# Four reorderings around the waits of a two-layer gated cross-attention and expert kernel

**Profile.** How to read it: one execution, slowest core, us unless ns; L and a number is a source line. 1 busy time by engine, 2 the same in 40 slices (tenths; PEclk the granted TensorE clock), 3 DMA queues, 4 the chain that set the end, 5 groups by cost and what they waited for, 6 DMA issues and landing times.

```text
span 825.7 us, 16186 instructions
## 1 busy us (share of the span) xinstructions
PE 789.1 (96%) x5509; PEld 680.7 (82%) x5510; DVE 358.6 (43%) x937; ACT 333.0 (40%) x885; POOL 394.2 (48%) x482
## 2 busy tenths in 40 slices
PE   5999997899999999999997989999999999999997
PEld 5889986799999999999996878998676777777775
DVE  4487888363111111111113788876583222222227
ACT  2456664453333333333332345666442322333331
POOL 5601213776777777777742201111105666667610
PEclk9999999799999999999998999999999999999999
DMA  7901105566777777777745920100101122222228
GB/s 226 348 11 49 50 21 198 142 191 175 210 209 210 208 209 206 200 188 193 203 92 161 363 66 27 40 27 21 46 13 40 59 65 64 64 64 64 72 79 277
DMA packets 60134, 106.35 MB, mean 129 GB/s; under 512 B 9293, under 2 KB 49824, under 8 KB 55080
## 3 DMA queue, kind: packets, MB, share of 16 engines
q0 software_dynamic: 21312, 66.55, 29.8%
q1 hardware_dynamic: 38039, 38.79, 14.5%
q10 hardware_dynamic: 720, 0.17, 0.1%
HBM read 86.82 MB, written 18.67 MB: 128 GB/s over the span
## 4 chain that ended last, share of the span: by engine, by line
PE 85%; DVE 6%; DMA 5%; issue 2%; ACT 1%; SPq 0%; POOL 0%; DVEq 0%; POOLq 0%; ACTq 0%
PE PS L1883 17%; PE PS L1892 16%; PE PS L1967 14%; PE PS L1986 7%; PE PS L1714 7%; PE PS L1696 4%; PE PS L1737 4%; PE PS L1617 3%; PE PS L1668 3%; PE PS L1977 2%; PE PS L1593 1%; DMA arena<-parts 1%; PE PS L1958 1%; DMA X<-in_x_dram 1%; PE PS L1872 1%
## 5 line engine op out<-in xcount | busy, mean ns | idle before, releaser
L823 ACT ACTIVATE arena<-PS,arena 128x128 f32<-128x128 f32 x312 | 88.9, 368 | 176.1 <-PE PS L1883 176.1
L1883 PEld LDWEIGHTS PS<-arena,W 128*128 128x128 f32 x1248 | 146.8, 193 | 4.5 <-ACT arena L811 2.4
L1967 PE MATMUL PS<-W 128*128 (+1 forms) x440 | 148.6, 460 | 0.9 <-ACT W L851 0.9
L1883 PE MATMUL PS<-arena,W 128*128 128x128 f32 x1248 | 147.5, 277 | 1.9 <-ACT arena L811 1.7
L1892 PE MATMUL PS<-W,arena 128*128 x624 | 141.2, 379 | 0.7 <-DVE arena L1459 0.7
L1892 PEld LDWEIGHTS PS<-W,arena 128*128 128x128 f32 x624 | 115.9, 191 | 15.2 <-issue 1.1
L434 POOL TENSOR_SCALAR small<-small 128x1 f32<-128x1 f32 (+1 forms) x48 | 10.5, 219 | 207.2 <-DVE small L1080 174.5
L1459 DVE TENSOR_TENSOR arena<-PS,AW 128x256 f32<-128x256 f32 x39 | 16.6, 425 | 210.1 <-PE PS L1892 194.6
L1967 PEld LDWEIGHTS PS<-W 128*128 128x128 f32 x440 | 78.7, 190 | 28.2 <-ACT W L851 1.4
L457 POOL DMA_INDIRECT share<-shares,row_of x78 | 73.8, 946 | 25.6 <-issue 23.1
L1986 PE MATMUL PS<-W 128*128 (+1 forms) x330 | 80.7, 380 | 0.7 <-ACT W L860 0.6
(11 more groups left out here) (297 smaller groups left out, 1123.5 us busy)
## 6 DMA issues: line engine op xcount, KB each, us to landing
W<-in_L_ffn_w_dram SPq DMA_DIRECT2D x8, 1024.0 KB, 11.7
rows<-XN SPq DMA_DIRECT2D x32, 128.0 KB, 1.7
arena<-parts SPq DMA_DIRECT2D x16, 256.0 KB, 3.9
W<-in_L_ffn_w_gate_dram SPq DMA_DIRECT2D x8, 352.0 KB, 7.1
W<-in_L_ffn_w_up_dram SPq DMA_DIRECT2D x8, 352.0 KB, 7.5
X<-in_x_dram SPq DMA_DIRECT2D x4, 512.0 KB, 9.9
sums<-X SPq DMA_DIRECT2D x4, 512.0 KB, 3.0
X<-sums SPq DMA_DIRECT2D x4, 512.0 KB, 6.0
```

The costliest lines, as they stand in the source:

```text
L823: last = nc.scalar.activation(FB["HT"][:, u, 4 * s + c], PS[:, 2 * u + s, c * P:(c + 1) * P], ACT.Gelu, bias=BC[:, u, 4 * s + c:4 * s + c ...
L1883: last = nc.tensor.matmul(PS[:, 2 * u + s, c * P:(c + 1) * P], W1S[q][:, k, (4 * s + c) * P:(4 * s + c + 1) * P], FB["XT"][:, u, k], start ...
L1967: last = nc.tensor.matmul(PS[:, 2 * u + s, 0:F1], FS["XT"][:, u, k], W1a[:, bass.ds(ex * WG1 + (s * KC + k) * F1, F1)], start=k == 0, stop ...
```

**Starting point.**

- median of 3 runs: 829.33 us (826.23 to 830.07)
- profiled execution, its own time: 827.61 us
- its span in the trace: 825.7 us
- TensorE busy (PE): 789.1 us, 96%
- VectorE busy (DVE): 358.6 us, 43%
- ScalarE busy (ACT): 333.0 us, 40%
- GpSimd busy (POOL): 394.2 us, 48%
- chain that ended last, share of PE: 85%
- mean granted TensorE clock: 0.987

**Task.**

```python
def _L0_xattn_ref(q, kv, W_qkv, W_proj, b_proj):       # 16 heads of 16
    kv_qkv = (kv @ W_qkv).reshape(B, N_kv, 3, H, hd)
    k = jnp.transpose(kv_qkv[:, :, 1], (0, 2, 1, 3))
    v = jnp.transpose(kv_qkv[:, :, 2], (0, 2, 1, 3))
    ...
    attn = jax.nn.softmax(attn, axis=-1)
    x = jnp.einsum('bhqk,bhkd->bhqd', attn, v)
    ...
    return x @ W_proj + b_proj

def _L0_ffn_ref(x, gate_w, w1, b1, w2, b2):            # 8 experts, top 2, F = 1024
    ...
    h = jax.nn.gelu(jnp.einsum('td,edf->etf', xf, w1) + b1[:, None, :], approximate=False)
    y = jnp.einsum('etf,efd->etd', h, w2) + b2[:, None, :]
    ...

def _L1_xattn_ref(q, kv, Wq, Wkv, Wc):                 # one key and value head, rows picked by argmax
    qp = jnp.einsum('bld,ed->ble', q, Wq)
    scores = jnp.einsum('bld,bmd->blm', qp, kv)
    idx = jnp.argmax(scores, axis=-1)
    mem = jnp.take_along_axis(kv, idx[..., None], axis=1)
    mkv = jnp.einsum('bld,ed->ble', mem, Wkv)
    ...

# _L1_ffn_ref: 8 experts, top 2, I = 352, silu(g) * u, and one shared expert

    x = x + jnp.tanh(g_xattn[0]) * _L0_xattn_ref(_layernorm(x, axis=-1), ctx_1024, ...)
    x = x + jnp.tanh(g_ffn[0]) * _L0_ffn_ref(_layernorm(x, axis=-1), ...)
    x = x + jnp.tanh(g_xattn[1]) * _L1_xattn_ref(_layernorm(x, axis=-1), ctx_1024, ...)
    x = x + jnp.tanh(g_ffn[1]) * _L1_ffn_ref(_layernorm(x, axis=-1), ...)
```

**Modification.** Five edits, each a move of instructions or of buffers.

- The Tanh of the gates and the scaling of the projection's bias move on ScalarE from ahead of the first repeated context to the third pair; on TensorE the first layer's values of batch 0 come ahead of the second pair instead of behind it.
- The dummy Gelu that loads the table moves to the end of ScalarE's turn for the last tile of the first layer's attention.
- In the second layer batch 1's values are computed behind the first scores, in banks 6 and 5 instead of 7 and 1. ScalarE keeps them behind the first exponents; TensorE's wait for that moves to the first tile's second group of transposes. Batch 1's repeated context moves to another part of the arena.
- Eight products on the identity matrix stand ahead of the wait for the context, and four ahead of the wait for the copied context.

```diff
@@ -58,6 +58,7 @@
 GA = NG // 2
 FIRST = -(-(HALF_T * P * TOPK - NE * (P - 1)) // P)
 HEAD = 12
+WARM = 8
 ORDER1 = ([("shared", t) for t in range(EARLY)] + [("routed", j) for j in range(NS)]
           + [("shared", t) for t in range(EARLY, NT)])
 LATE = EARLY + NS
@@ -261,7 +262,7 @@
         ctx_raw = ctx_at[0:NK].rearrange("p (b d) -> p b d", b=NB)
         Xt = X[:, :].rearrange("p (t d) -> p t d", t=NT)
         V_full = ctx_at
-        CR_late = arena[:, 0:2 * HK].rearrange("p (k n) -> p k n", k=KC)
+        CR_late = arena[:, 2 * HK:4 * HK].rearrange("p (k n) -> p k n", k=KC)
         xtile = x.rearrange("b (t p) d -> p (b t) d", p=P)
         otile = out.rearrange("b (t p) d -> p (b t) d", p=P)
         W1S = [W[:, at * W0E:(at + 1) * W0E].rearrange("p (k n) -> p k n", k=KC) for at in (2, 3, 0, 1)]
@@ -652,7 +653,7 @@
 
 
             if L and b:
-                return 7, 1
+                return 6, 5
             if b:
                 return (6 if f else 7), 5
             return (2 if f else 0), 1
@@ -700,19 +701,24 @@
             def keep_values():
 
                 act.wait_ge(a["v_ready"], 2)
-                nc.scalar.activation(V_full, PS[:, 7], ACT.Copy)
+                nc.scalar.activation(V_full, PS[:, 6], ACT.Copy)
                 rows = ROWS[JT - 1]
-                nc.scalar.activation(V_part[0:rows], PS[0:rows, 1, 2 * P:3 * P], ACT.Copy).then_inc(a["v_kept"], 1)
+                nc.scalar.activation(V_part[0:rows], PS[0:rows, 5, 2 * P:3 * P], ACT.Copy).then_inc(a["v_kept"], 1)
 
             repeat_context(0)
             if L:
                 repeat_context(1)
-                keep_values()
             for p in range(NPAIR + 1):
                 if p < NPAIR:
                     keep_x_t(p)
                 if p:
                     keep_q(p - 1)
+                if L == 0 and p == 2:
+                    act.wait_ge(U["gates_loaded"], 48)
+                    nc.scalar.activation(TG[:], TG[:], ACT.Tanh).then_inc(U["bproj_ready"], 1)
+                    act.wait_ge(U["bproj_ready"], 1)
+                    nc.scalar.activation(bproj[:], bproj[:], ACT.Copy, scale=TG[:, 0:1]
+                                         ).then_inc(U["bproj_ready"], 1)
                 if L == 0 and p == 3:
                     repeat_context(1)
 
@@ -784,8 +790,12 @@
                 if i < NT:
                     exponents(i, 0)
                     exponents(i, 1)
+                    if L and i == 0:
+                        keep_values()
                 if i >= 7 and i % 4 == 3:
                     keep_logits(i // 4 - 1)
+                if L == 0 and i == NT - 1:
+                    nc.scalar.activation(mark[:, 2:3], onec[:], ACT.Gelu)
 
             def weigh():
 
@@ -838,7 +848,6 @@
             keep_turned(NT + 1)
             normalise(NT - 2)
             keep_turned(NT + 2)
-            nc.scalar.activation(mark[:, 2:3], onec[:], ACT.Gelu)
             keep_xt(0, 0)
             normalise(NT - 1)
             over_quads(act, step_gelu)
@@ -904,10 +913,6 @@
             nc.scalar.activation(b1t[:].rearrange("p (e c) -> p c e", e=NE),
                                  PS[:, 1, 0:NE * FC0].rearrange("p (c e) -> p c e", e=NE),
                                  ACT.Copy).then_inc(U["ctx_copied"], 1)
-            act.wait_ge(U["gates_loaded"], 48)
-            nc.scalar.activation(TG[:], TG[:], ACT.Tanh).then_inc(U["bproj_ready"], 1)
-            act.wait_ge(U["bproj_ready"], 1)
-            nc.scalar.activation(bproj[:], bproj[:], ACT.Copy, scale=TG[:, 0:1]).then_inc(U["bproj_ready"], 1)
             act_experts0(act, *act_attention(act, 0))
 
             act.wait_ge(U["w1_t"], 1)
@@ -1599,8 +1604,6 @@
             def turn(p):
 
                 pe.wait_ge(a["ln_done"], p + 1)
-                if L and p == 1:
-                    pe.wait_ge(a["v_kept"], 1)
                 reach(pe, a["x_t_copied"], p - 1)
                 for q in range(2):
                     for k in range(KC):
@@ -1683,8 +1686,11 @@
 
                 pe.wait_ge(a["exp_done"], 2 * i + (1 if n == 0 else 2))
                 reach(pe, a["p_copied"], 3 * i + n - 1)
-                if L == 0 and i == 0 and n == 1:
-                    pe.wait_ge(a["v_built"], 4)
+                if i == 0 and n == 1:
+                    if L:
+                        pe.wait_ge(a["v_kept"], 1)
+                    else:
+                        pe.wait_ge(a["v_built"], 4)
                 if n == 0:
 
                     reach(pe, U["lg_set"], L * NBATCH + min((i + 1) // 4 - 1, NBATCH - 1))
@@ -1789,11 +1795,10 @@
             keys()
             if L:
                 values(0)
-                values(1)
             for p in range(NPAIR + 2):
                 if p < NPAIR:
                     turn(p)
-                if L == 0 and p == 1:
+                if L == 0 and p == 0:
                     values(0)
                 if 1 <= p <= NPAIR:
                     queries(p - 1)
@@ -1805,7 +1810,7 @@
             for i in range(NT + 1):
                 if i < NT:
                     scores(i)
-                if L == 0 and i == 0:
+                if i == 0:
                     values(1)
                 if 1 <= i <= NT:
                     turn_p(i - 1, 0)
@@ -2027,8 +2032,10 @@
 
         @block.tensor
         def _(pe):
+            pe.wait_ge(U["consts_set"], 1)
+            for _ in range(WARM):
+                nc.tensor.matmul(PS[:, 3, 0:P], ident[:], ident[:], start=True, stop=True)
             pe.wait_ge(U["ctx_loaded"], 16)
-            pe.wait_ge(U["consts_set"], 1)
             for b in range(NB):
                 for k in range(KC):
                     last = nc.tensor.transpose(PS[:, 0, (k * NB + b) * NK:(k * NB + b + 1) * NK],
@@ -2038,6 +2045,8 @@
             for c in range(FC0):
                 last = nc.tensor.transpose(PS[:, 1, c * NE:(c + 1) * NE], b1f[:, c * P:(c + 1) * P], ident[0:NE, 0:NE])
             last.then_inc(U["ctx_t"], 1)
+            for _ in range(WARM // 2):
+                nc.tensor.matmul(PS[:, 3, 0:P], ident[:], ident[:], start=True, stop=True)
             pe.wait_ge(U["ctx_copied"], 1)
             pe.wait_ge(U["attn_w_loaded"], 16)
             pe_experts0(pe, *pe_attention(pe, 0))
```

**Effect.** New time over old: 0.9946, so faster.

The kernel after takes 824.17 us in the median of 8 runs (821.73 to 825.12), against 829.00 us (826.23 to 830.07) for 8 runs of the kernel before, three of which stand in the table ahead: a ratio of 0.9946, 95% interval 0.9935 to 0.9956. (The ratio is estimated from all the runs and isn't quite the quotient of the two medians.) In a second session, the same kernel gave 0.9954 (0.9939 to 0.9969). By these ratios that is 3.8 to 4.5 us, a little more than the 3.7 us forecast and inside the range. The profiled execution took 825.12 us, with a span of 823.3 us, so this pair of spans (825.7 and 823.3) differs by less than the medians do. Part of that is one wait near the end. In this trace VectorE waits 1.70 us for a transfer, the multiplication behind it is late, and TensorE waits 2.28 us for that; the same wait is 0.48 us in the trace of before, and there is none in a second trace of after.

What follows compares the result with a forecast made beforehand. TensorE was taken to bound the kernel nearly everywhere, so only its waits could give time. Start 2.0, Gelu's table 1.7 and second layer 0 sum to 3.7 us: 829.3 to 825.6 us, range 822.5 to 829.5.

Steps and rivals of the forecast that it cites:

- The start, forecast 2.0 us: First layer's start: earlier context and values ahead of the second pair fill TensorE's 1.69 us wait, gaining 2.0 us.
- the products at 0: Start of the kernel: the warm-up products may delay the keys a little or save a little, counted as 0.
- The step that missed: First layer's start: the values, taken as 7 us long, start near 12.0 and fill the hole.
- Tanh on ScalarE in the third pair: First layer's start: Tanh and the scaling, moved later on ScalarE, should fit in its idle time.
- Gelu's table, forecast 1.7 us: First experts: table load moved from ahead of the releasing copy, 1.4 us plus 0.3 from a shorter half-clock stretch.
- The further 0.3 for a shorter half-clock stretch: First experts: less TensorE idleness may shorten the half-clock stretch, gaining 0.3 us more.
- The second layer, forecast 0: Second layer: moving half the values behind the first scores has gains and losses that sum to 0.
- one term was too small: Second layer: a 2.8 us hole, then transposes and queries at half clock, about 1 us lost.
- 0.5 us gained at the first pair: Second layer's start: halving the values computed while the inputs come gains 0.5 us at most.
- about 1 us won back at the first scores: Second layer: the moved half (3.5 us) fills the 3.29 us wait, 484 to 488 goes to full clock, about 1 us back.
- The way to end slower: Second layer: half clock through several queries and a delayed first softmax cost 5 to 6 us: 831; over 0.5% slower 0.04.
- The chances: Whole kernel: faster by over 0.5% 0.40, within 0.5% 0.56, slower by over 0.5% 0.04.

**Why the prediction was right, and where a step of it was not.**

**The main cause.** The time went from 829.0 to 824.2 us (forecast: 825.6). The start of the kernel made the largest part: with its edits alone the kernel took 825.80 us against 827.68, a ratio of 0.9977 (0.9959 to 0.9994), that is 1.9 us. Gelu's table, moved on top of that, made most of the rest (the whole took 823.91 us in the same session), and the second layer's edit gave nothing that can be told from chance. In the traces, the start got shorter by about 2.4 us and the passage to the first experts by about 1.4 us, both where idle stretches of TensorE were closed. That closing the stretch at the start is by itself what saves the time isn't shown (see what stays open). The marks of eleven traces:

- Start. The last query product of the first layer ended at 38.19, 36.62 and 36.52 us in the three traces that have the old start (the kernel before twice, and that kernel with Gelu's load moved alone), and between 34.31 and 35.13 us in the five with all of the new start: means 37.11 and 34.72, a difference of 2.4 us.
- First experts. From the inversion of the routing to the second layer's first transposes it took 299.41 to 301.03 us in five traces with Gelu's load in its old place (mean 300.05), and 298.22 to 299.06 in six with the new one (mean 298.67): 1.4 us.
- Second layer. From its first transposes to its third scores it took 49.90 us in the mean of six traces with the old order, 49.65 in five with the new one: 0.25 us.

- Behind that. From the third scores to the end it took 336.5 us in the mean of the five with the new order in the second layer, 336.0 in the six with the old one: 0.5 us lost. Much of it is the one late transfer near the end of the first trace of after, where TensorE waits 2.28 us; this wait lies between 0 and 2.28 us in the eleven traces, and they don't show that an edit causes it.

The first three sum to about 4.0 us, all four to about 3.5; measured were ratios of 0.9946 and 0.9954 in two sessions, that is 4.5 and 3.8 us.

**The start, forecast 2.0 us, was nearly right in size and wrong in its make-up.** The forecast was that the values would start near 12.0 us, last 7 us and fill the hole of 1.69 us. In the kernel after they started at 13.56, not at 12.0, because the twelve products delay the keys from 8.73 to 10.89 us; the forecast had put the products at 0, a term without rows behind it. And the values lasted 4.61 us, not 7.09. In the traces the hole does double harm: it costs its own 1.2 to 1.7 us, and behind it the products run on at half pace for some time. With the hole, the values took 7.09, 5.97 and 5.81 us in three traces; in all eight traces without it, however it was closed, 4.61 to 4.82 us. With four empty products put into the hole and no work moved, the values took 4.61 us and the last query product came at 35.15 us. The step that missed is the length of the values: it was read from a row without asking at what pace the row ran. Between 14 and 16 us TensorE ran 20 instructions after and 11 before. That the late start and the short values together gave the 2 us that were forecast is luck.

The start has a floor that the forecast didn't name. In the two traces where TensorE reached full pace soonest (values from 11.04 and 11.15 us, 2.4 to 2.5 us ahead of the trace of after), the last query product came only 0.7 to 0.8 us sooner, at 34.46 and 34.31 us: TensorE waited 1.06 us for the fourth pair of normalised tokens, since VectorE was busy almost without a break from 14.8 us until it had them, at about 21.5 us.

The Trainium skill, page "TensorE: Matmul & The Clock Gate", part 1 on the clock gate, says that the number of slow products at a start varies from run to run of the same kernel. The two traces of the unchanged kernel, with values of 7.09 and 5.97 us, agree.

**The twelve products were not needed for the clock.** Without them, but with the values in the new order, the values took 4.82 us and the last query product ended at 34.42 us. With them, but the old order, it ended at 35.02 us. Either closes the hole. In two of the six traces with the products TensorE ran at full pace from about 7 and 8 us, sooner than without them, but the floor above took most of that back. By time, the kernel after without the products had a ratio of 0.9971 (0.9955 to 0.9986), which overlaps both measurements of the whole; whether they help at all is open.

**Tanh on ScalarE in the third pair was right to be put at nothing.** It runs at 23.04 us with the scaling, 0.7 us together, and TensorE goes on without a wait.

**Gelu's table, forecast 1.7 us, gave about 1.4.** The wait ahead of the first expert products went from 1.74 to 0.47 us, 1.27 us of the 1.4 forecast. The further 0.3 for a shorter half-clock stretch did not show in the first pair of traces: the first 16 instructions of the expert products took 3.78 us in after against 3.46 before, so the stretch from the inversion to the second layer went down by 0.63 us only (299.41 to 298.78). The mean over all traces is larger, since the moment at which the clock comes back also moves. By time, moving Gelu's table as the only edit gave 1.0002 (0.9987 to 1.0016), which does not show a gain. With the new start in place a gain shows: the whole took 1.9 us less than the start's edits alone (823.91 and 825.80 us, one session), and the kernel after with the load back at the experts had a ratio of 0.9965 (0.9950 to 0.9980), 1.0 us more than the kernel with start and Gelu's load moved and the second layer left as it was (825.01 and 824.06 us, one session), though the intervals of these last two overlap. In the trace with Gelu's table moved alone the clock fell to 0.50 between 128 and 133 us, and the stretch up to the inversion of the routing took 1.3 us more. The Trainium skill, page "ScalarE: Activation LUTs", section "What ACT_TABLE_LOAD costs", gives a load about 1283 ns and a drain of about 1380 ns beside it. The load here is 1.28 us, in agreement; a drain doesn't show, as the load started at 148.06 and the call behind it at 149.36.

**The second layer, forecast 0, was right in its sum, and one term was too small.** The forecast was 0.5 us gained at the first pair, about 1 us lost in queries behind a hole, about 1 us won back at the first scores. Measured from the layer's first transposes: the first pair's came 0.43 us sooner (11.68 to 11.25), the third pair's 1.31 us later (15.92 to 17.23), and from the first scores to the third it took 9.25 us instead of 10.28. So the hole (2.95 us, forecast 2.8) and the half clock behind it cost 1.7 us and not 1, and in this pair of traces the third scores came 0.2 us later; over all traces they came 0.25 us sooner, which can't be told from 0. With the second layer put back into the old order, the kernel took 824.06 us, ratio 0.9953 (0.9933 to 0.9973): the same as the whole.

**The way to end slower did not happen.** Half clock behind the hole lasted for two pairs' transposes (1.11 us each instead of 0.60) and one pair's queries (3.56 us instead of 1.89), and not for several pairs' queries; and keeping the values (copies of 0.58 and 0.27 us on ScalarE from 481.68) made no wait of TensorE that the trace shows.

**The chances.** 0.56 was given to within 0.5% and 0.40 to faster by more; the measured 0.54% lies just across. With the forecast of 3.7 us at 0.45%, that could hardly be told apart.

**What stays open.** With only the hole filled, the kernel's total was that of before (0.9998, 0.9985 to 1.0012), though its trace had gained 3.04 us at the start. That trace lost it between 126 and 132 us, where the clock is at half behind a wait of 1.74 us that other kernels have too without a fall of the clock. Two of eleven traces show such a fall (cost 3.0 and 1.3 us), both of kernels without the new start. That the new start makes the fall rare would explain it, but the timed runs don't bear it out: averaged over the span and over twelve runs each, the granted clock was 0.984 with the hole filled and 0.984 with the start's edits alone, and yet the former took 827.72 us and the latter 825.80, in one session and with nearly the same end of the start in their traces (35.15 and 34.97 us). So the faster values are shown to come from closing the hole, but not that this shortens the kernel; moving the values and Tanh may bring something that the marks don't show, or the trace with the hole filled is not like its timed runs. The parts alone also sum to less (start alone 0.9977, Gelu alone 1.0002) than the whole's 0.9946 to 0.9954; the intervals are too wide to say that this is more than chance. Traces were taken once or twice of each kernel, so a segment's mean rests on few values.

**What to carry to other kernels.**

Before a wait of TensorE is priced, look at what the products behind it take: here a hole of 1.2 to 1.7 us, early in the kernel, was followed by values of 5.8 to 7.1 us that take 4.6 at full pace, so in the traces closing it brought more than its length. That was the gain up to the end of the start only: with nothing but the hole filled, the kernel's time stayed the same (0.9998), so a gain at a mark still has to be found again in the time. Fill such a hole by moving work into it where the order allows; empty products close it too, but they can delay what they stand ahead of (twelve of them put the keys off by 2.2 us in four traces of six, by 0.4 and 0.9 us in the others). Where stops of TensorE are left in a kernel, one trace of each version isn't enough: the same marks moved by up to 1.6 us between two traces of the same kernel, as much as an edit of this kind brings.

**What was not expected of the hardware.**

- The granted clock's column doesn't show the slow start. It reads 1.00 from 14 to 16 us in both kernels; the counts of TensorE's instructions, the first in each row (x11 before, x20 after), do. Before, then after:

```profile
14.00:16.00 2.00, 2.00 (x11) 2.00 (x10) 2.00 (x4) 0.60 (x1) 0.19 (x1) 1.00 0.05 18
```

```profile
14.00:16.00 2.00, 2.00 (x20) 2.00 (x19) 2.00 (x4) 0.36 (x1) 0.00 (x1) 1.00 0.05 18
```

- The same wait of 1.74 us left the clock at 1.00 in one trace and took it to 0.50 in two others, for some 5 to 6 us.
- Products at half pace run with no idle time between them, so they read as a busy engine, and no list of waits has them. Only their mean length tells.
